# Four buffers per kind in the first front of a graph-and-slice-attention kernel, and own buffers for two late transposes

### What does this kernel compute?

```python
h   = layernorm(x)
for layer in (1, 2):                       # relu between the layers
    xp   = relu(h @ W_proj + b_proj)
    aggr = segment_sum(xp[src], dst) / max(count, 1)
    o    = aggr @ W_l + b_l + h @ W_r
    h    = o / max(norm(o), 1e-12)
x = x + h
x = x + slice_attention(layernorm(x))      # 8 heads, 64 slices
```

### Which lines change?

In the front (k = 0) there are now four slots each for the raw tile, the normalised tile, the halves, the turned halves and the stored h @ W_r, and the PSUM results of the projection, of h @ W_r and of the product with W_l alternate between two banks. The engines' order moves: the DVE normalises tile n + 2 in step n (before, n + 1) and makes y's low half of tile n - 3 (before, n - 2); PE projects tile n - 1 ahead of the product with W_l of tile n - 2; ACT begins a step with the relu and ends it with y's high half. The hardware loops of the front are unrolled, some semaphores are merged, and four more buffers are cleared at the start. In the other front (k = 1) h @ W_r alternates between two banks in its tiles, and tiles 22 and 23 get halves and turned halves of their own, which lie where the first residual rows are loaded later; that load now waits until the front's last projection.

```diff
+    SLOTS = 4
+    IN_SLOT = [len(range(j, T, SLOTS)) for j in range(SLOTS)]
...
+        r = Runs(r.base, range(-(-r.at // row_words), T), row_words, -(-LEAD * SUB * D5 // 16) * 8, row_words)
+        x_slot = [r.take([TN, C]) for _ in range(SLOTS)]
+        halves_slot = [r.take([P, 2 * C], F16) for _ in range(SLOTS)]
+        hT_slot = [r.take([P, 2 * KC, P], F16, 8) for _ in range(SLOTS)]
+        xr_slot = [r.take([TN, C]) for _ in range(2)]
...
-        x_in, xn = o_t[:, 0:2], o_t[:, 2:4]
+        xn_slot = [o_t[:, j, :] for j in range(SLOTS)]
...
+        xr_slot = [xr_o[:, 0, :], *xr_slot, xr_o[:, 1, :]]
...
+        r.at = -(-mark // 8) * 8
+        late_hT = [r.take([P, 2 * KC, P], F16) for _ in range(2)]
+        late_halves = [r.take([P, 2 * C], F16) for _ in range(2)]
...
+        def halves_of(k, n, par):
+            return halves_slot[n % SLOTS] if k == 0 else late_halves[n - EARLIER - 2] if is_late(n) else halves[:, par]
+
+        def hT_of(k, n, par):
+            return hT_slot[n % SLOTS] if k == 0 else late_hT[n - EARLIER - 2] if is_late(n) else hT[:, par]
...
+        def xp_bank(k, par):
+            return 5 if k else (5, 4)[par]
+
+        def xr_bank(k, par):
+            return ((7, 1), (7, 4))[k][par]
+
+        def y_bank(k, n):
+            return 6 if k else (6, 0)[n % 2]
...
             def turn(k, n, par):
                 sp.wait_ge(lows_ready, T * k + n + 1)
-                if n >= 2:
-                    sp.wait_ge(xr_done[k], n - 1)
-                sp.dma_start_transpose(hT[:, par], halves[:, par]).then_inc(hT_in[par], 16)
+                if k == 0:
+                    if n >= SLOTS:
+                        sp.wait_ge(xr_done[0], n - SLOTS + 1)
+                elif is_late(n):
+                    sp.wait_ge(built, GROUPS)
+                elif n == LAST:
+                    sp.wait_ge(xr_done[1], EARLIER + 1)
+                elif n >= 2:
+                    sp.wait_ge(xr_done[1], n - 1)
+                sp.dma_start_transpose(hT_of(k, n, par), halves_of(k, n, par)).then_inc(hT_sem(k, n, par), 16)
...
-            sp.wait_ge(xn_ready, 1)
-            load_x(2, 0)
+            load_x(2)
+            load_x(3)
             sp.wait_ge(consts, 1)
-            turn(0, 0, 0)
-            sp.wait_ge(xn_ready, 2)
-            load_x(3, 1)
-            turn(0, 1, 1)
-            load_weights(w_raw[:, 2], Wp2, w_raw_in[1])
-            load_weights(w_raw[:, 3], Wr2, w_raw_in[1])
-
-            for n in range(2, T):
-                if n + 2 < T:
+            for n in range(T):
+                if n + SLOTS < T:
                     sp.wait_ge(xn_ready, n + 1)
-                    load_x(n + 2, n % 2)
+                    load_x(n + SLOTS)
                 turn(0, n, n % 2)
+                if n == 1:
+                    load_weights(w_raw[:, 2], Wp2, w_raw_in[1])
+                    load_weights(w_raw[:, 3], Wr2, w_raw_in[1])
...
+            turn(1, EARLIER + 3, 1)
...
-                for n in ((EARLIER + 3,), (LAST,), ())[piece]:
-                    turn(1, n, n % 2)
+                if piece == 0:
+                    turn(1, LAST, 0)
...
+            sp.wait_ge(xr_done[1], T)
             for j in range(CT):
                 load_res(j, j, True)
...
+            for cleared in halves_slot:
+                pool.memset(cleared, 0.0)
...
             def project(k, n, par, half_n):
 
-                pe.wait_ge(hT_in[par], turns(k, half_n + 1, par))
-                if not isinstance(n, int) or n >= 1:
-                    pe.wait_ge(xpT_ready[k], n)
+                pe.wait_ge(hT_sem(k, n, par), turns(k, n, par, half_n) + 16)
+                h = hT_of(k, n, par)
+                lead = 1 if k else 2
+                if not isinstance(n, int) or n >= lead:
+                    pe.wait_ge(xpT_ready[k], n - lead + 1)
                 for mc in range(KC):
                     steps = [(a, b, kc) for kc in range(KC) for a, b in TERMS]
                     for a, b, kc in steps:
-                        last = pe.matmul(ps[:, 5, mc * TN:(mc + 1) * TN], wp[:, b, kc, mc * P:(mc + 1) * P], hT[:, par, a * KC + kc, 0:TN],
+                        last = pe.matmul(ps[:, xp_bank(k, par), mc * TN:(mc + 1) * TN], wp[:, b, kc, mc * P:(mc + 1) * P], h[:, a * KC + kc, 0:TN],
                                          start=(a, b, kc) == steps[0], stop=(a, b, kc) == steps[-1])
                 last.then_inc(xpT_done[k], 1)
-                if not isinstance(n, int) or n >= 1:
-                    pe.wait_ge(xr_ready[k], n)
+                if not isinstance(n, int) or n >= 2:
+                    pe.wait_ge(xr_ready[k], n - 1)
                 for a, b, kc in steps:
-                    last = pe.matmul(ps[0:TN, 7, 0:C], hT[:, par, a * KC + kc, 0:TN], wr[:, b, kc, :],
+                    last = pe.matmul(ps[0:TN, xr_bank(k, par), 0:C], h[:, a * KC + kc, 0:TN], wr[:, b, kc, :],
                                      start=(a, b, kc) == steps[0], stop=(a, b, kc) == steps[-1])
                 last.then_inc(xr_done[k], 1)
 
             def times_wl(k, n, par):
                 pe.wait_ge(xpT_ready[k], n + 1)
-                if not isinstance(n, int) or n >= 1:
-                    pe.wait_ge(lo_ready[k], n)
+                lead = 1 if k else 2
+                if not isinstance(n, int) or n >= lead:
+                    pe.wait_ge(lo_ready[k], n - lead + 1)
                 for kc in range(KC):
-                    last = pe.matmul(ps[0:TN, 6, 0:C], xpT[:, par, kc, :], wl[:, kc, :], start=(kc == 0), stop=(kc == 1))
+                    last = pe.matmul(ps[0:TN, y_bank(k, n), 0:C], xpT[:, par, kc, :], wl[:, kc, :], start=(kc == 0), stop=(kc == 1))
                 last.then_inc(y_done[k], 1)
 
-            def front(n, par, half_n):
-
-                if not isinstance(n, int) or n >= 2:
-                    times_wl(0, n - 2, par)
-                if not isinstance(n, int) or 1 <= n <= T:
-                    project(0, n - 1, 1 - par, half_n)
+            def front(n):
+
+                if 1 <= n <= T:
+                    project(0, n - 1, (n - 1) % 2, 0)
+                if n >= 2:
+                    times_wl(0, n - 2, n % 2)
...
             def rows_high(k, n, par, half_n, src):
                 act.wait_ge((xn_ready, h_ready)[k], n + 1)
-                if k or not isinstance(n, int) or n >= 2:
-                    act.wait_ge(hT_in[par], turns(k, half_n, par))
-                act.activation(halves[0:TN, par, 0:C], src, ACT.Copy).then_inc(highs_ready, 1)
+                if k and is_late(n):
+                    act.wait_ge(built, GROUPS)
+                elif k or n >= SLOTS:
+                    act.wait_ge(hT_sem(k, n, par), turns(k, n, par, half_n))
+                act.activation(halves_of(k, n, par)[0:TN, 0:C], src, ACT.Copy).then_inc(highs_ready, 1)
...
-            def front(n, par, half_n):
-                if not isinstance(n, int) or n >= 2:
-                    high(0, n - 2, y[0:TN, bass.ds(n - 2, 1), 0:C].rearrange("p a c -> p (a c)"))
-                if not isinstance(n, int) or n + 1 < T:
-                    rows_high(0, n + 1, 1 - par, half_n, xn[:, 1 - par, :])
-                if not isinstance(n, int) or 1 <= n <= T:
-                    projected(0, n - 1, 1 - par)
-                if not isinstance(n, int) or n + 2 < T:
-                    std_of(n + 2, par)
-                if not isinstance(n, int) or n >= 2:
-                    store_xr(n - 2, par)
-
-            def store_xr(n, par):
+            def front(n):
+                if 1 <= n <= T:
+                    projected(0, n - 1, (n - 1) % 2)
+                if n + 2 < T:
+                    rows_high(0, n + 2, n % 2, 0, xn_slot[(n + 2) % SLOTS])
+                if n + 3 < T:
+                    std_of(n + 3, (n + 1) % 2)
+                if n >= 2:
+                    high(0, n - 2, y[0:TN, n - 2, 0:C])
+                    store_xr(n - 2)
+
+            def store_xr(n):
                 act.wait_ge(xr_ready[0], n + 1)
-                to = xr_dram[bass.ds(n, 1)].rearrange("a p c -> p (a c)")
                 for first, end in ((0, SPLIT), (SPLIT, TN)):
-                    act.dma_start(to[first:end], xr_o[first:end, par, :]).then_inc(xr_stored[0][par], 16)
+                    act.dma_start(xr_dram[n, first:end], xr_slot[n % SLOTS][first:end]).then_inc(xr_stored[0][n % SLOTS], 16)
...
+            def add_bias(n):
+                if n >= SLOTS:
+                    dve.wait_ge(xr_stored[0][n % SLOTS], LOADED * (n // SLOTS))
+                xr_out(0, n, n % 2, xr_slot[n % SLOTS])
...
-            def front(n, par, loads):
-
-                if not isinstance(n, int) or n + 1 < T:
-                    norm_x(n + 1, 1 - par)
-                if not isinstance(n, int) or n + 2 < T:
-                    row_stats_x(n + 2, par, loads)
-                if later(n, 2):
-                    low(0, n - 2, y[0:TN, bass.ds(n - 2, 1), :].rearrange("p a c -> p (a c)"))
```

(162 more changed lines are left out.)

86 lines of the change are left out of this document (40 added, 46 removed).

### Where does the old version spend its time?

One profiled execution on the slowest core, in us unless ns is written; L12 is line 12 of the kernel. 1 busy time (PEld: TensorE's weight loads), 2 busy tenths in 40 slices (PEclk: granted clock), 3 DMA queues, 4 the chain that ended last, 5 costly groups with the idle time before them and its releaser, 6 DMA issues. The chain is left out here.

```text
span 627.6 us, 13578 instructions
## 1 busy us (share of the span) xinstructions
PE 572.3 (91%) x4008; PEld 421.4 (67%) x4008; DVE 383.9 (61%) x1060; ACT 284.5 (45%) x641; POOL 175.3 (28%) x243
## 2 busy tenths in 40 slices
PE   3867679899999999999998799999999999899898
PEld 3756567666776777767776565666666666577798
DVE  3768777777668676865843105324457789696432
ACT  2334456777666666766753102010144465663200
POOL 4073411001212222312223101101314466686000
PEclk9979898999999999999999999999999999799999
DMA  7575564310122222122215912123424344476165
GB/s 153 106 120 122 114 156 92 90 46 11 43 65 68 49 51 66 34 64 67 66 43 142 236 42 85 53 60 98 132 80 113 74 105 108 84 160 128 45 193 164
DMA packets 96693, 58.49 MB, mean 93 GB/s; under 512 B 62906, under 2 KB 92973, under 8 KB 96577
## 3 DMA queue, kind: packets, MB, share of 16 engines
q1 hardware_dynamic: 83837, 39.66, 27.7%
q0 software_dynamic: 5104, 11.78, 7.4%
q10 hardware_dynamic: 7700, 6.41, 3.6%
HBM read 27.63 MB, written 17.05 MB: 71 GB/s over the span
## 5 line engine op out<-in xcount | busy, mean ns | idle before, releaser
L1023 PE MATMUL ps<-y,adj 125*125 125x512 f16 x1250 | 301.3, 379 | 2.7 <-ACT adj L1373 1.7
L1023 PEld LDWEIGHTS ps<-y,adj 125*125 125x125 f16 (+1 forms) x1250 | 159.2, 136 | 76.1 <-ACT adj L1373 1.8
L1373 ACT ACTIVATE adj<-ps 128x500 f16<-128x500 f32 (+1 forms) x156 | 117.3, 757 | 46.0 <-PE ps L963 42.9
L1872 DVE SCALAR_TENSOR_TENSOR work<-ps,rcnt,work 125x256 f32<-125x256 f32 x100 | 48.0, 483 | 108.7 <-PE ps L1023 53.5
L683 POOL TENSOR_TENSOR work<-work 125x256 f16<-125x256 f32 x39 | 33.6, 861 | 209.2 <-ACT work L1324 209.2
L1694 DVE TENSOR_TENSOR work<-work,low_t 128x512 f16<-128x512 f16 x157 | 68.8, 438 | 16.5 <-PE ps L963 15.8
L945 PE MATMUL ps<-wl,work 128*125 128x256 f32 x200 | 56.6, 407 | 18.9 <-ACT work L1331 15.1
L963 PEld LDWEIGHTS ps<-work 128*128 128x128 f16 x628 | 49.1, 99 | 31.8 <-DVE work L1695 5.2
L1409 ACT ACTIVATE ps<-work 125x256 f32<-125x256 f32 x50 | 19.8, 395 | 104.1 <-DVE work L1872 104.0
L1695 DVE TENSOR_TENSOR work<-work,key_t 128x500 f16<-128x500 f16 x157 | 65.5, 417 | 0.0
L963 PE MATMUL ps<-work 128*128 128x125 f16 x628 | 62.8, 223 | 1.1 <-DVE work L1695 0.9
(11 more groups left out here) (228 smaller groups left out, 694.3 us busy)
## 6 DMA issues: line engine op xcount, KB each, us to landing
work<-in_x SPq DMA_DIRECT2D x50, 112.0 KB
work<-xr_scratch SPq DMA_DIRECT2D x50, 112.0 KB
adj<-x_scratch SPq DMA_DIRECT2D x50, 112.0 KB
xr_scratch<-work POOLq DMA_DIRECT2D x25, 125.0 KB, 2.6
x_scratch<-work POOLq DMA_DIRECT2D x25, 125.0 KB, 2.2
xr_scratch<-work ACTq DMA_DIRECT2D x25, 112.0 KB
out<-adj ACTq DMA_DIRECT2D x25, 112.0 KB
y_scratch<-work POOLq DMA_DIRECT2D x20, 125.0 KB, 2.5
```

Of the source, the lines that this page charges most:

```text
L1023: last = pe.matmul(ps[0:TN, j % AGG_BANKS[k], :], adj[0:TN, t, bass.ds(TN * n, TN)], y[0:TN, t, :], start=(t == 0), stop=(t == LAST))
L1373: act.activation(adj[:, :, bass.ds(g * SUB * D5, SUB * D5)].rearrange("p s (q d) -> p q s d", q=SUB), ps[:, BANK[q % GC], 0:SUB * KEYS].re ...
L1872: last = dve.scalar_tensor_tensor(out=o, in0=ps[0:TN, j % AGG_BANKS[k], half * C:(half + 1) * C], scalar=rcnt[0:TN, bass.ds(n, 1)], in1=o, ...
```

### How fast was the old version?

| | us |
|---|---|
| median of three runs | 629.82 |
| the profiled execution | 629.17 |
| its span in the trace | 627.6 |
| PE busy | 572.3 (91%) |
| DVE busy | 383.9 (61%) |
| ACT busy | 284.5 (45%) |

### Did it help?

Faster: a run takes 1.5% less time than it did.

The changed kernel takes 620.69 us (median of four runs, 617.96 to 621.65); the kernel before took 630.18 us beside it. The ratio is 0.9846, with a 95% interval of 0.9809 to 0.9884: 9.5 us or 1.5% faster. The profiled execution took 621.3 us, with a span of 619.7 us (before 627.6).

A forecast was written before the change was run, and what follows sets the result against it. The prediction took the DVE, with 78.4 us of work in the front's 104 us, as what is left to bound the front, which is on the path; 629.8 - 10 - 3 = 616.8, say 617 us, range 609 to 625.

The forecast's parts named there:

- 10 us in the front: Front, 14 to 118 us: about 10 us shorter if the DVE's two removed waits, 13.4 us, come back nearly whole.
- 3 us at the change of layers: Change of layers, where PE waits 3.6 us for transposes: own buffers for tiles 22 and 23 give about 3 us.
- the ways to a loss: Idle time only moves to x loads and edge lookups, clears delay the start, residual load stalls: about 632 us; slower 0.03.
- the later load of the residual rows: Layer 2's start: estimated to have slack behind the first four tiles' aggregation; in the losing case it stalls layer 2's first tiles.
- the DVE's waits: Front: two DVE waits, for stores and for ACT's high half of y, together 13.4 us, removed by construction.
- 7.9 us for stores to free a buffer: Front: the DVE's wait for stores of h @ W_r, 7.9 us, removed because the stores get four slots.
- The relu wait: Front: PE's 15.1 us for the relu ahead of the W_l product, removed by placing the next tile's projection between.
- that for ACT's high half of y: Front: the DVE's 5.5 us wait for ACT's high half of y, removed by taking the low half a step later.
- a kind of wait that it had allowed for: Start of the front: some of the idle time turns into waits for the loads and index lookups.
- that tiles 22 and 23 would be turned earlier: Change of layers: with buffers of their own these tiles are turned earlier, which gives about 3 us.

### Why was the prediction right, and where it was not?

The prediction was 617 us within 609 to 625, from 10 us in the front and 3 us at the change of layers. The time is 620.7 us, but both terms missed, in opposite directions, so it is partly luck that the sum came close. Measured as the lead over the kernel before at the same matmul of the traces, the front gave 14.0 us, the first tile of layer 2's front, inside layer 1's aggregation, took 3.0 back, and the change of layers took 2.3; 7.9 us were left at the end of the span. Of the ways to a loss that the prediction named, the first projection started 0.4 us later, the DVE waited 3.4 us for the edge lookup, and the later load of the residual rows cost nothing, as the lead stayed at 8.2 us behind it.

**The main cause: the DVE waited for buffers in the front, and four slots instead of two let it run on.** The prediction's sum rested on the DVE's waits, above all 7.9 us for stores to free a buffer. With the four slots (and unrolled loops) as the only change of the front, the front from its first projection to the first aggregation matmul takes 87.0 us instead of 97.8; with the whole change it takes 83.45. These are the busy times in that stretch before, with the slots alone, with the whole change, and with the whole change but for its part at the change of layers:

```profile
core 0: us, PE busy (x) PEld busy (x) DVE busy (x) ACT busy (x) POOL busy (x), PEclk, DMA share, GB/s
20.68:118.46 97.78, 74.06 (x613) 62.33 (x613) 75.98 (x259) 49.19 (x144) 31.00 (x34) 0.93 0.55 117
...
22.45:109.47 87.02, 69.06 (x614) 56.84 (x613) 75.50 (x259) 48.64 (x144) 30.85 (x34) 1.00 0.60 130
...
21.04:104.49 83.45, 66.21 (x613) 56.40 (x613) 73.27 (x254) 47.17 (x142) 31.85 (x34) 0.98 0.61 127
...
23.49:106.76 83.27, 68.84 (x614) 59.03 (x613) 72.42 (x254) 47.46 (x142) 31.25 (x34) 0.94 0.63 126
```

The DVE is idle for 21.8 us of it before, 11.5 us with the slots alone and 10.2 us with the whole change. So with the slots alone 10.3 of the 10.8 us gained are idle time of the DVE. With the whole change it is 11.6 of 14.3 us; the other 2.7 us are DVE work that no longer lies in the stretch, some of it moved ahead of the first projection (6.78 us busy in the first 14 us, before 5.24). Which waits went is in the traces. Here are those of the kernel before, 20 to 118 us, of which the 3.1 us lie almost wholly ahead of the first projection:

```profile
DVE work L1641 <- DMA xr_scratch<-work: 7.9, 5, 2.9
DVE y L1637 <- ACT y L1341: 5.5, 9, 1.2
DVE work L1641 <- PE ps L936: 3.6, 6, 0.9
DVE adj L1731 <- PE ps L979: 3.1, 1, 3.1
DVE work L1621 <- DMA work<-in_x: 1.7, 3, 0.8
...
```

And with the slots alone, 22 to 110 us, where the 2.0 us lie ahead in the same way:

```profile
DVE y L1679 <- ACT y L1383: 3.9, 8, 0.7
DVE work L1683 <- PE ps L977: 2.2, 3, 1.0
DVE adj L1773 <- PE ps L1021: 2.0, 1, 2.0
DVE adj L1683 <- PE ps L977: 1.9, 4, 0.8
...
```

The waits for stores and loads, 7.9 + 1.7 us, are gone. The Trainium skill, page "Trainium Kernel Development and Optimization", section "Best Practices", advises to double-buffer so that DMA and compute overlap; this case's trace shows 7.9 us of DVE waits that two buffers left and four removed.

How large the share of the slots is stays open between a half and three quarters. In the front of the traces it is 10.8 of 14.3 us. By whole times it is 4.6 us or 0.8% (0.3 to 1.3) against 9.5 us or 1.5% (1.2 to 1.9) for the whole change. The lengths of the front come from one execution each, and the clock differed: the front before ran at 1.2 GHz for 13.7 us (a mean of 0.93), that with the slots alone never (1.00). In that stretch the DVE's waits for PE's h @ W_r and for ACT's high half of y, which a slower TensorE could lengthen, fell only from 9.1 to 8.0 us. So little of the gain seems to be the clock, but no two traces of one and the same kernel settle it. A kernel with the slots and two PSUM banks per kind had 3.4 us at 1.2 GHz and a front of 86.1 us. The whole change's gain is not the clock: the last of the four lines has the same front, 83.3 us long with 10.2 us at 1.2 GHz. What the unrolled loops give by themselves was not tried.

**The relu wait was named as removed, and it was not what cost time.** PE's 15.1 us ahead of the product with W_l looked like the largest item. With the slots alone, 12.3 us of it were there and the front was still 10.8 us shorter: PE was idle there, but it was not the limit. The sum rested on the DVE's waits instead and was right in that, but its term for the front was too small, 10 us where 14.0 came. Of the two waits that it counted, the one for stores went as forecast, while that for ACT's high half of y fell from 5.5 to 2.2 us and did not vanish, and the 3.4 us for the edge lookup came up, a kind of wait that it had allowed for. It left out what else went: 1.7 us of waits for loads, 2.6 us of waits for h @ W_r on PE (3.6 to 1.0 us), and the 2.7 us of work.

**The new orders look like one package.** Put back singly, one PSUM bank per kind made the front 91.3 us long and one tile of look-ahead 88.6, both longer than with none of the new orders and banks (87.0). With one bank PE waited 15.5 us for the DVE to take the low half of y, which comes a step later now and so needs the second bank; with one tile of look-ahead PE waited 15.0 us for transposes, since its new order needs the tile turned a step earlier. The waits are plain, but the lengths are of one execution each, and by whole times the intervals of these kernels overlap that of the slots alone; that half of the package costs more than none is not shown. Together the new orders and banks bring 3.6 us of front beyond the slots (87.0 to 83.45 us).

**The step that failed: that tiles 22 and 23 would be turned earlier, for 3 us.** The prediction gave 3 us for buffers of their own, and the place cost 2.3 us instead. The buffers are free, but the rows come no earlier. This is the timeline of the changed kernel at the change of layers (start, duration, engine and operation, idle time before it):

```profile
323.17 0.61 DVE L1957 TENSOR_SCALAR work<-work 125x256 f32<-125x256 f32 x2
...
330.97 0.60 ACT L1373 ACTIVATE work<-ps,bias_p 128x125 f32<-128x125 f32 x2
...
331.46 0.41 ACT L1366 ACTIVATE work<-work 125x256 f16<-125x256 f32 x1
...
331.96 0.67 POOL L722 TENSOR_TENSOR work<-work 125x256 f16<-125x256 f32 x1 [4.69 <-ACT work L1366]
...
336.55 0.83 PE L971 MATMUL ps<-work,wp 128*128 128x125 f16 x12 [2.47 <-DMA work<-work]
...
342.43 8.78 PE L1063 MATMUL ps<-y,adj 125*125 125x512 f16 x32 [1.35 <-DMA y<-y_scratch]
```

The DVE finishes tiles 22 and 23 at 323.8 us. ACT takes the high half of tile 23 at 331.46, since in its program that stands behind the relu of tile 21 (330.97); before, the same instruction ran at 342.31 us, 10.85 us later, which is just the lead that the changed kernel has in the matmuls around it. PE's wait for the transpose fell only from 3.0 to 2.5 us. Against that, the first load of y now stands behind one more transpose in its queue, and PE waits 1.4 us for it.

The rest of the 2.3 us is the clock. The 32 matmuls of the last line took 8.78 us; before they took 7.07 us:

```profile
352.34 7.07 PE L1023 MATMUL ps<-y,adj 125*125 125x512 f16 x32
```
```profile
338.00:348.00 10.00, 7.57 (x27) 4.36 (x26) 1.27 (x3) 0.80 (x3) 1.59 (x3) 0.83 1.13 248
```

A mean of 0.83 over these 10 us is 3.4 us at 1.2 GHz, after idle times of 2.47, 1.08 and 1.35 us in the 8.4 us before 342.43. It costs 8.78 - 7.07 = 1.7 us. With this part alone put back the lead across this place stayed (8.3 to 8.6 us). In the two traces of kernels that kept the part and had no drop of the clock there (the slots alone, and one tile of look-ahead), it went from 7.8 to 7.9 and from 5.1 to 4.4 us. So the part is worth about nothing, and the drop comes on top in some executions. It stands in four of the six traces of kernels with the part, which lost 0.6 to 2.3 us here, and in neither of the two without it; that is too few to show that the part makes it more likely.

**What was not foreseen: 3.0 us lost at layer 2's first tile.** Its transpose was issued at 140.31 us and PE got it at 144.32, after 4.0 us; before, it took 2.5 us (154.28 to 156.76). PE waits 2.06 us (before 0.53), and then its clock is down for 3.4 us, which again costs up to 1.7. These are the DMA queues of the two kernels over the 10 us around it (packets, MB, share of the engines' time), first before, then changed:

```profile
q1 hardware_dynamic: 698, 0.26, 10.6%
q8 instruction: 1, 0.02, 0.9%
```
```profile
q1 hardware_dynamic: 698, 0.26, 23.2%
q8 instruction: 1, 0.02, 0.8%
```

The same 698 packets took twice the engines' time. The single packets of the traces point to the reason (a code packet is one of the queue that the profile names "instruction"):

```
                 code packet (16384 bytes)         packets of 4 to 256 bytes held over 0.3 us
before           152.11 us, took 1.39 us           none (transpose issued at 154.28)
changed          141.53 us, took 1.35 us           13, from 142.09, the longest 1.54 us
slots alone      146.47 us, took 0.96 us           13, from 147.06, the longest 1.12 us
slots and banks  144.73 us, took 1.75 us           13, from 145.21, the longest 2.03 us
```

Before, such a packet (of program code, by the name of its queue) was through before the transpose was issued. In the changed kernel it falls into the transpose, and 13 small packets of the transpose that start while it runs all end together, 0.8 us after it. The Trainium skill, page "DMA: Bandwidth & Descriptors", section "Queues, rings and completion order", says that each DMA engine takes turns between its queues packet by packet and drains a whole packet first. The traces fit that, though they do not tell the 16 engines apart. The six other kernels run here, with all or part of the changed front, had this collision too. They lost 0.9 to 1.4 us of their lead there, but for one that lost 3.5 us, and only that one had a drop of the clock at the place, as the changed kernel had. Whether the unrolled loops moved the code packet was not tried, nor was the packet taken away to see the loss go.

### What carries over to other kernels?

When engines work in order through shared buffers, do not price the largest wait, but ask of each busy engine what its waits hold up, and test it: here PE (78% busy) and the DVE (75%) looked alike, yet with four slots the DVE's 7.9 us for stores went and the front was 10.8 us shorter in the trace, while 12.3 of PE's 15.1 us for the relu were still there. Test a bundle of reorderings by adding its parts as well as by taking them away, since parts that need one another can each look indispensable when removed. A buffer of its own starts a transfer earlier only if the engine that fills it also comes to it earlier in its program.

### What did the runs show of the hardware?

Where a 16 KB packet of the queue named "instruction" fell into a transpose, small packets of the transpose took up to 2.03 us, and the projection got its tile 4.0 us after the issue instead of 2.5 us. Spells of 1.2 GHz lay at other places from trace to trace: 10.2 us of them in the front of one kernel and 3.4 us in that of another with the same front gave lengths of 83.3 and 83.45 us, while 3.4 us of it in the dense aggregation cost 1.7 us, half its length.
